# First group of an attention and feed-forward kernel: two weight chunks in probability buffers, low parts on VectorE, another order

### What does this kernel compute?

```python
h = layernorm(x)                                   # x: 1 x 1024 x 512, no learned scale
q, k, v = h @ wq, h @ wk, h @ wv                   # 32 query heads, 8 key/value heads, 128 wide
q, k = rope(q), rope(k)
s = q @ k.T / sqrt(128) + causal_mask              # per head; each k, v serves 4 query heads
x1 = x + layernorm((softmax(s) @ v).merge_heads() @ wo)
w_q = per group of 128: nearest(w / scale) * scale, scale = max|w| / 6     # 512 x 512, 15 levels
x_q = per token: nearest(clip(layernorm(x1), -3, 3) / scale) * scale
out = x1 + layernorm(x_q @ w_q.T + bias)
```

### What was edited?

Only the lead-in differs. Chunks 2 and 3 of the first group are loaded into probability buffers 0 and 1, not into the stage, and each chunk of that group has a semaphore of its own, so that none of the four loads waits. The low parts of these chunks are made on VectorE (step h), not on GpSimd. The first lists of all five queues have another order. The waits of the later groups count from the new totals.

```diff
     ("TensorE", "first"): """
-        N0' N1' N2' N3' N4' N5' P0' P1' N6' P2' N7' U0' P3' S0' S1' S2' S3' S4' P4' S5' S6' S7' P5' O0' O1'
-        O2' U1' S8' S9' S10'""",
+        N0' N1' N2' N3' N4' P0' N5' P1' N6' P2' N7' U0' P3' S0' S1' S2' S3' S4' S5' P4' O0' S6' S7' P5' O1'
+        U1' S8' S9' S10' O2'""",
     ("TensorE", "body"): """
...
     ("ScalarE", "first"): """
-        K0' K1' N0' N1' N2' K2' N3' K3' N4' N5' L0' y0' C0' N6' N7' L1' U0' V0' C1' C2' y1' S0' S1' S2' S3'
-        y2' S4' S5' E0' C3' y3' E1' L2' E2' E3' S6' U1' C4' L3' O0' C5' S7' V1' E4' E5'""",
+        N0' y0' N1' N2' K0' K1' K2' N3' N4' K3' L0' L1' N5' y1' N6' C0' U0' C1' N7' L2' V0' C2' y2' S0' S1'
+        S2' C3' S3' L3' S4' S5' E0' y3' E1' S6' E2' O0' C4' E3' U1' V1' E4' C5' S7' E5'""",
     ("ScalarE", "body"): """
...
     ("VectorE", "first"): """
-        A0' A1' B0' B1' A2' A3' I0' B2' N0' N1' N2' A4' B3' A5' A6' N3' B4' B5' Z0' B6' A7' N4' N5' P0' B7'
-        Y0' P1' N6' C0' N7' P2' C1' C2' V0' P3' S0' S1' S2' D0' Y1' S3' D1' S4' R0' D2' D3' R1' P4' S5' Y2'
-        D4' D5' C3' S6' S7' P5' Y3' R2' O0' D6' C4' C5' D7' V1' S8' R3'""",
+        A0' B0' Z0' A1' A2' A3' B1' B2' A4' N0' A5' B3' B4' B5' N1' N2' h0' h1' N3' h2' h3' N4' A6' I0' Y0'
+        P0' A7' B6' N5' P1' C0' N6' B7' P2' N7' Y1' C1' C2' V0' P3' S0' S1' S2' D0' D1' S3' S4' D2' Y2' S5'
+        C3' D3' R0' R1' D4' R2' P4' D5' S6' S7' O0' Y3' P5' D6' C4' C5' D7' V1' S8' R3'""",
     ("VectorE", "body"): """
...
     ("GpSimd", "first"): """
-        A0' A1' K0' A2' K1' A3' A4' K2' A5' K3' A6' A7' P0' P1' L0' P2' P3' P4' E0' L1' E1' L2' P5' E2' L3'
-        O0' E3' M0'""",
+        A0' A1' A2' A3' A4' A5' A6' P0' A7' L0' P1' L1' P2' P3' E0' L2' L3' E1' P4' O0' E2' P5' E3' M0'""",
     ("GpSimd", "body"): """
...
     ("DMA", "first"): """
-        x0' x1' K0' x2' K1' m0' e0' x3' K2' K3' w0' c0' L0' L1' n0' D0' D1' I0' D2' L2' J0' D3' I1' D4' D5'
-        L3' q0' I2' D6' J1' D7'""",
+        x0' w0' x1' e0' x2' x3' K0' K1' K2' K3' m0' c0' L0' L1' L2' L3' n0' D0' D1' D2' I0' I1' J0' D3' D4'
+        D5' q0' I2' J1' D6' D7'""",
     ("DMA", "body"): """
...
         staged = [sem("staged0"), sem("staged1")]
+        first_staged = [sem(f"first_staged{kt}") for kt in range(KT)]
         stage_free = sem("stage_free")
...
+        def first_group(G):
+            return isinstance(G, int) and G == 0
+
+        def chunk_room(G, kt):
+
+            return prob[:, kt - 2, 0:QKVW] if first_group(G) and kt >= 2 else stage[:, kt % 2, :]
+
         def rotated(n):
...
             def load_qkv(G, kt):
-                sp.wait_ge(stage_free, upto(CHUNKS, G, kt - 1))
                 rows = slice(kt * P, (kt + 1) * P)
-                b = kt % 2
-                sp.dma_start(stage[:, b, 0:QW], wq[rows, bass.ds(G * QW, QW)]).then_inc(staged[b], 16)
-                sp.dma_start(stage[:, b, QW:QKW], wk[rows, bass.ds(G * P, P)]).then_inc(staged[b], 16)
-                sp.dma_start(stage[:, b, QKW:QKVW], wv[rows, bass.ds(G * P, P)]).then_inc(staged[b], 16)
+                to = chunk_room(G, kt)
+                done = first_staged[kt] if first_group(G) else staged[kt % 2]
+                if not first_group(G):
+                    sp.wait_ge(stage_free, upto(CHUNKS, G, kt - 1))
+                sp.dma_start(to[:, 0:QW], wq[rows, bass.ds(G * QW, QW)]).then_inc(done, 16)
+                sp.dma_start(to[:, QW:QKW], wk[rows, bass.ds(G * P, P)]).then_inc(done, 16)
+                sp.dma_start(to[:, QKW:QKVW], wv[rows, bass.ds(G * P, P)]).then_inc(done, 16)
...
                     act.wait_ge(proj_done, upto(PAIRS, G, 0))
-                act.wait_ge(staged[kt % 2], STAGED * G + STAGED_QKV * (kt // 2 + 1))
+                if first_group(G):
+                    act.wait_ge(first_staged[kt], STAGED_QKV)
+                else:
+                    act.wait_ge(staged[kt % 2], STAGED * G + STAGED_QKV * (kt // 2 - 1))
                 nc.scalar.copy(wqkv_hi[:, kt, :].rearrange("p (h r d) -> p h r d", r=2, d=P // 2),
-                               stage[:, kt % 2, :].rearrange("p (h d r) -> p h r d", r=2, d=P // 2)).then_inc(split_hi, 1)
+                               chunk_room(G, kt).rearrange("p (h d r) -> p h r d", r=2, d=P // 2)).then_inc(split_hi, 1)
...
                     act.wait_ge(y_done, upto(TILES, G, 0))
-                act.wait_ge(staged[h % 2], STAGED * G + 2 * STAGED_QKV + STAGED_WO * (h // 2 + 1))
+                act.wait_ge(staged[h % 2], STAGED * G + STAGED_WO * (h // 2 + 1))
                 nc.scalar.copy(wo_hi[:, h, :], stage[:, h % 2, 0:DIM]).then_inc(split_hi, 1)
...
+            def first_low_qkv(G, kt):
+                dve.wait_ge(split_hi, CHUNKS * G + kt + 1)
+
+                halves = [w[:, kt, :].rearrange("p (h r d) -> p h r d", r=2, d=P // 2) for w in (wqkv_hi, wqkv_lo)]
+                src = chunk_room(G, kt).rearrange("p (h d r) -> p h r d", r=2, d=P // 2)
+                nc.vector.tensor_tensor(halves[1], src, halves[0].bitcast(F32), ALU.subtract).then_inc(stage_free, 1)
+
             def low_x(banks, t):
...
                         bf16_constants()
+                    elif kind == "h":
+                        first_low_qkv(g + nxt, n)
                     elif kind == "Z":
...
```

### What does the profiler show before the change?

The page is one execution under the profiler, slowest core; times in us unless marked ns, Lnnn a source line. Parts: engine busy times, 40 slices in busy tenths (PEclk is TensorE's granted clock), DMA queues, the critical chain, the costliest instruction groups (busy, mean ns, idle before and its releaser), DMA issues.

```text
span 1024.4 us, 16580 instructions
## 1 busy us (share of the span) xinstructions
PE 922.7 (90%) x4272; PEld 751.0 (73%) x4272; DVE 793.2 (77%) x1287; ACT 589.6 (58%) x1161; POOL 724.6 (71%) x580
## 2 busy tenths in 40 slices
PE   2875999999999999989998999989998999899864
PEld 1664887877887877877886877877887788777643
DVE  6879777786869686877878686887778696889863
ACT  2477554466545653565555654556446564568984
POOL 5315778587776868587777867587758778588885
PEclk9986999999999999999999999999999999999996
DMA  7014664266525564356515563456525652566301
GB/s 238 13 36 115 161 164 114 58 154 164 140 60 138 150 148 107 74 146 167 142 45 147 155 154 78 99 150 167 127 55 146 156 146 67 128 201 174 90 32 61
DMA packets 153577, 124.61 MB, mean 122 GB/s; under 512 B 33616, under 2 KB 132176, under 8 KB 153552
## 3 DMA queue, kind: packets, MB, share of 16 engines
q1 hardware_dynamic: 153552, 124.33, 47.1%
HBM read 45.48 MB, written 3.28 MB: 48 GB/s over the span
## 4 chain that ended last, share of the span: by engine, by line
POOL 48%; issue 31%; PE 8%; DVE 7%; ACT 2%; SPq 1%; POOLq 1%; DMA 1%; DVEq 0%; ACTq 0%
POOL pT L961 25%; POOL rope_a L956 8%; POOL wqkv_lo L945 5%; POOL oT_lo L966 5%; PE ps_s L611 3%; POOL wo_lo L949 2%; SPq L494 1%; PE ps_r L663 1%; POOL rstd L938 1%; PE ps_s L634 1%; DVE x_sb L1044 1%; PE ps_s L635 1%; PE ps_s L636 1%; DVE prob L1118 1%; PE ps_s L693 1%
## 5 line engine op out<-in xcount | busy, mean ns | idle before, releaser
L961 POOL TENSOR_TENSOR pT<-pT,pT_hi 128x512 fp32r<-128x512 f32 x288 | 373.7, 1318 | 140.7 <-ACT pT_hi L798 140.5
L788 ACT ACTIVATE prob<-ps_s,neg_max 128x128 f32<-128x128 f32 (+7 forms) x256 | 188.3, 738 | 132.3 <-DVE neg_max L1113 94.0
L798 ACT CAST pT_hi<-pT 128x512 fp32r<-128x512 f32 x288 | 172.3, 619 | 122.4 <-PE ps_o L650 77.2
L1118 DVE STREAM_TRANSPOSE prob<-prob 128x768 f32<-128x768 f32 (+4 forms) x192 | 185.3, 968 | 69.8 <-ACT prob L788 69.2
L1113 DVE CUSTOM_DVE_ANT_0 ps_s<-ps_s,mask_b 128x128 f32<-128x128 f32 (+7 forms) x256 | 188.9, 768 | 20.1 <-PE ps_s L636 19.3
L634 PE MATMUL ps_s<-kT_hi,qT_hi 128*128 128x512 f32 (+3 forms) x384 | 136.8, 356 | 18.2 <-ACT prob L788 7.9
L648 PE MATMUL ps_o<-pT_hi,v_hi 128*128 128x512 f32 x288 | 118.7, 412 | 31.3 <-DVE o_sb L1134 23.5
L956 POOL TENSOR_TENSOR rope_a<-rope_a,rope_b 128x1024 f32<-128x1024 f32 (+1 forms) x48 | 106.1, 2210 | 41.4 <-DVE rope_b L1091 41.4
L635 PE MATMUL ps_s<-kT_lo,qT_hi 128*128 128x512 f32 (+3 forms) x384 | 133.2, 347 | 0.0
L636 PE MATMUL ps_s<-kT_hi,qT_lo 128*128 128x512 f32 (+3 forms) x384 | 133.0, 346 | 0.0
L611 PE MATMUL ps_s<-xT_hi,wqkv_hi 128*128 128x512 f32 x384 | 121.8, 398 | 3.1 <-ACT prob L788 3.1
(11 more groups left out here) (103 smaller groups left out, 1619.3 us busy)
## 6 DMA issues: line engine op xcount, KB each, us to landing
pT<-prob SPq DMA_DIRECT2D x192, 128.0 KB, 2.6
pT<-prob SPq DMA_DIRECT2D x192, 96.0 KB, 2.4
inv_b<-inverses SPq DMA_DIRECT2D x64, 256.0 KB, 3.5
pT<-prob SPq DMA_DIRECT2D x128, 112.0 KB, 2.6
pT<-prob SPq DMA_DIRECT2D x128, 80.0 KB, 2.2
stage<-in_L_attn_wq_dram SPq DMA_DIRECT2D x32, 256.0 KB, 2.6
stage<-in_L_attn_wo_dram SPq DMA_DIRECT2D x64, 128.0 KB, 2.9
pT<-prob SPq DMA_DIRECT2D x64, 64.0 KB, 2.1
```

The costliest lines, as they stand in the source:

```text
L788: nc.scalar.activation(to[:, i], src, ACT.Exp, bias=neg_max[:, c:c + 1], scale=-1.0, accum_out=row_sum[:, c:c + 1]).then_inc(exp_done, 1)
L798: nc.scalar.copy(by_quad(pT_hi[:, b % HI_BUFS, :]), pT_block(b).bitcast(F32)).then_inc(pT_hi_done, 1)
L961: nc.gpsimd.tensor_tensor(block, block.bitcast(F32), by_quad(pT_hi[:, b % HI_BUFS, :]).bitcast(F32), ALU.subtract).then_inc(pT_lo_done, 1)
L1118: nc.vector.transpose(prob_unit(u), prob_unit(u)).then_inc(prob_turned, 1)
```

### How long did it take before?

| | before |
|---|---|
| median of 3 runs, us | 1024.76 (1022.99 to 1025.54) |
| profiled execution, us | 1026.15 |
| its span, us | 1024.4 |
| busy PE / DVE / ACT / POOL, us | 922.7 / 793.2 / 589.6 / 724.6 |
| chain that ended last | POOL 48%, issue 31%, PE 8%, DVE 7%, ACT 2% |

### What happened to the run time?

About level: a run takes 0.45% less time than it did.

The changed kernel takes 1018.35 us, the median of 6 runs (1016.47 to 1019.47), where the kernel before took 1023.33 us (6 runs, 1022.63 to 1025.54). The ratio is 0.9955, with a 95% interval of 0.9938 to 0.9972: faster by about 4.6 us. The profiled execution of before, at 1026.15 us, is one of its longer ones (the median of 27 later runs is 1022.78 us); that of after took 1019.21 us, so the two traces differ by 7 us where the medians differ by 5.

The account below looks back on a forecast made before the run. No engine was taken as full in the lead-in; its dependent chain moves every later stage. Gains of 2.5 and 6.2 us, less about 2 given back, made near 6.5 us: 1018 us, range 1011.5 to 1023.

Parts of the forecast that it names:

- Up to 6.2 us off the chain: Lead-in, ScalarE: rounding the third weight row before the first exponentials, not between units 3 and 4, frees up to 6.2 us.
- The projection 2 to 3 us earlier: Start of the lead-in: the first projection follows the fifth transpose of x, at about 23 us instead of 25.70.
- the quantising in front of the rotation: Late lead-in, VectorE: the fourth weight row's quantising, 1.65 us per contended step, still stands before the last rotation.
- VectorE gets 3.5 us more: Lead-in: four low parts at about 0.9 us each load VectorE where it is nearly full.
- what is given back: Lead-in: about 2 us lost to VectorE's added low parts and the 2.27 us weight-scale reduction moved ahead of x's statistics.

### Why was the prediction right?

**The time: right, and mostly for the reason given; that it fits to 0.4 us is luck.** 1018 us was forecast and 1018.35 us measured. The forecast took about 6.7 us off 1024.76 us, the median of the first three runs of before; six runs of before gave 1023.33 us, and the gain is 4.6 us (0.9955 of before). A gain put 2 us too high and a starting point put 1.4 us too high nearly cancel.

The main cause is that the rounding of the third feed-forward weight row no longer stands on ScalarE between the exponentials of units 3 and 4. Put back there alone, it makes the changed kernel 1026.88 us; that loss can overstate its worth, as the row's quantising then holds up unit 5's maxima, which it follows in the old order. Moving only the second and third rows in the old kernel gives 1019.38 us, a ratio of 0.9971 (0.9957 to 0.9984). The loop's first low part on GpSimd, here the mark of entry into the loop, then comes at 111.74 us, as with the whole change (111.37 us); two profiles of before have 118.67 and 117.63 us.

**"Up to 6.2 us off the chain": the right term and about the right size.** Unit 4's exponentials moved from 76.31 to 68.59 us, 7.7 us, of which 2.5 us had been won earlier (the fourth rotation: 57.77 to 55.23 us). That leaves 5.2 us for the row. Undoing the move cost 5.6 us at the entry into the loop.

**"The projection 2 to 3 us earlier": right as an event, not shown as a gain at the end.** It started at 22.79 instead of 25.35 us, and the prediction added 2.5 us for it to the sum. With the chunk placement and the low parts on VectorE alone, in the old order, it started at 24.41 us and the kernel took 1023.51 us, 0.9999 (0.9984 to 1.0013) of before. With the new order, but the old placement and the low parts on GpSimd, it was 1022.12 us, as chunk 2 had to wait for a stage buffer and the first rotation came 4 us later than with the whole change. So placement and low parts pay only together with the new order, in which the first row's rounding stands ahead of the chunks.

**Where the lead of the start goes.** Rows two and three moved alone reach the loop at the same moment as the whole change, without that lead. The fourth row's quantising, the store of the weight (1 MB, 5.7 us to landing) and the clearing on GpSimd (3.51 us) follow one another, and they end the lead-in together with the last rotation. With the quantising put behind that rotation, the rotation came at 84.46 instead of 88.46 us, but GpSimd then idled 7.53 us for the store, cleared at 97.94 instead of 94.36 us, entered the loop at 112.83 us, and the time stayed (0.9955 again). The prediction named the quantising in front of the rotation, but not the store and the clearing behind it. It also has the quantising "still" ahead of the last rotation; in the kernel before it stood behind it (from 90.32 us), and the change moved it ahead. The last rotation on the chain of before:

```profile
88.19 0.69 DVE rope_a L1087
```

**"VectorE gets 3.5 us more": the work came, the loss did not show.** The prediction took about 2 us off its sum for what is given back, this among it. The four low parts cost VectorE 3.65 us. But with placement and low parts alone, in the old order, VectorE was busy for 793.7 us, against 793.2 and 791.7 in two profiles of before. The added work is nearly made up, because the low parts on GpSimd had slowed the normalisation of x beside them: seven normalisations in the first 33 us took 6.74 us before and 3.61 us in that kernel. (The prediction set the one of 2.07 us at 22.47 us beside the third low part; it ran beside the fourth, from 22.40 us.) Timelines of VectorE and GpSimd in the kernel before, and of VectorE after:

```profile
12.96 2.06 DVE L1044 TENSOR_SCALAR x_sb<-x_sb,mean_var,rstd 128x512 f32<-128x512 f32 x1 [0.43 <-POOL rstd L938]
```

```profile
12.90 1.84 POOL L945 TENSOR_TENSOR wqkv_lo<-stage,wqkv_hi 128x768 fp32r<-128x768 f32 x1
```

```profile
13.24 1.13 DVE L1056 TENSOR_SCALAR x_sb<-x_sb,mean_var,rstd 128x512 f32<-128x512 f32 x2
```

One normalisation takes 2.06 us beside the low part and about 0.57 us without it. By the Trainium skill, page "SBUF — State Buffer", section "Who interferes with whom", VectorE and GpSimd share a pair of ports that one of them holds for a whole instruction; these rows agree.

That VectorE's total fell to 788.8 us with the whole change is not due to the low parts. With only the second and third rows moved, and the low parts still on GpSimd, it fell as far:

```profile
PE 920.2 (90%) x4272; PEld 749.2 (74%) x4272; DVE 788.1 (77%) x1287; ACT 589.9 (58%) x1161; POOL 725.5 (71%) x580
```

So the sum of 2.5 + 6.2 less 2 came near the 4.6 us by terms of another size: 5.2 us for the third row at unit 4, and a lead of the first projection that mostly ends where rotation, store and clearing meet.

**What stays open.** Whether the start's lead adds anything to the two moved rows is not resolved: 0.9955 and 0.9971 have overlapping intervals. The second row's share was not measured apart from the third's. Nor do the traces show where 3 of the 8.5 us come from that the third row, put back, costs in the medians.

TensorE's clock moved along with the change, and no run holds it fixed. Its granted clock stood at 0.5, the lower of two levels (1.2 and 2.4 GHz), in the lead-in of before for about 31 and 27 us in two profiles and in that of after for about 24 and 20 us. It was 20 us with rows two and three alone moved and 31 us with the third row put back (estimates, from the granted clock of each microsecond from 20 to 125 us). In the kernel before TensorE waited from 72.6 to 77.58 us for unit 4's exponentials, and after that wait a 512-wide matmul took 0.43 us up to 82 us, against 0.23 us at the higher level. The slower clock follows the wait there, so it is likely a part of what the row cost, but how large a part is not measured.

### What carries over to other kernels?

Work that has nothing to do with the main path (here the quantising of a late stage's weight) goes where its engine would wait, and all of its serial chain counts, down to the store and the clearing of the memory it borrowed. Before a lead at the start is added to a sum, follow it to the point where the chains meet: with the placement alone, 0.9 us at the first projection became nothing at the end. A subtraction that moves from GpSimd to VectorE need not cost VectorE its whole time, when what ran beside it was held up: four of them, 3.7 us, left VectorE's total at 793.7 us, against 793.2 and 791.7.

### What did the runs show of the hardware?

The same subtraction of 128 x 768 took 1.85 us on GpSimd and 0.92 us on VectorE. The Trainium skill, page "GPSIMD Engine Reference", section "3.1 Elementwise — side-by-side cycle accounting", gives a ratio of 1.96 for an addition; these rows agree.

VectorE's quantising steps that read two operands from SBUF take 0.69 us alone and 1.64 to 1.68 us while GpSimd adds or subtracts. GpSimd pays too: its 128 x 1024 sum took 3.40 us (at 41.38 us in the kernel after) beside a two-operand subtraction of VectorE of 1.23 us, and 2.39 us at 34.43 us.

The first projection starts with groups of two matmuls at 0.69 to 1.2 us before they settle at 0.62 us: three and six such groups in two profiles of before, six in both of after. The number changes between executions of one kernel, so a longer first projection is not shown to come from the change. The granted clock reads 1.00 in all four, so these records do not say why. The slow groups start 0.85 us apart, which is twice the 0.43 us of one matmul of that size where the granted clock reads 0.5 (before, at 79 us); settled groups start 0.46 us apart.
